# Gated expert loop: six of a pair's fourteen matrix products as one group of 64-row tiles

## The diff under test

In the gated layers the four high-weight products of a pair come first, then the four low-weight products, and the two dispatch products right behind them, ahead of the downward products. The low-weight products and the dispatch products use 64 rows each instead of 128: half 0 on rows 0 to 63 of TensorE, half 1 on rows 64 to 127, in turn. For the low weights this leaves out low weight times low input; for the dispatch products it leaves out rows that the selector has as zero for that half. The GELU layer keeps its full products and its order.

```diff
--- before.py
+++ after.py
@@ -395,33 +395,52 @@
 
                 return 2 * half + p // E
 
-            def product(p, k):
+            def cols(p, half):
+
+                return slice(half * HALF + p // E * CH, half * HALF + (p // E + 1) * CH)
+
+            def high(p, k):
 
                 e, read = p % E, S("gated") if k else S("act_done")
                 before = GBASE[l] if k else base
-                cols = [slice(half * HALF + p // E * CH, half * HALF + (p // E + 1) * CH) for half in range(2)]
                 for half in range(2):
                     if p:
                         pe.wait_ge(read, before + 2 * p + half - 1)
-
-                    nc.tensor.matmul(ps[:, 2 * k + half, :], w_hi[:, e, k, :], x2[:, cols[half]], start=True, stop=False)
+                    nc.tensor.matmul(ps[:, 2 * k + half, :], w_hi[:, e, k, :], x2[:, cols(p, half)], start=True, stop=False)
+
+            def low(p, k):
+
+                e = p % E
                 for half in range(2):
-
-                    nc.tensor.matmul(ps[:, 2 * k + half, :], w_lo[:, e, k, :], x2[:, cols[half]],
-                                     start=False, stop=True).then_inc(S("h2_done") if k else S("h1_done"), 1)
+                    if gelu:
+                        mm = nc.tensor.matmul(ps[:, 2 * k + half, :], w_lo[:, e, k, :], x2[:, cols(p, half)],
+                                              start=False, stop=True)
+                    else:
+                        rows = slice(64 * half, 64 * half + 64)
+                        mm = nc.tensor.matmul(ps[:, 2 * k + half, :], w_lo[rows, e, k, :], x2[rows, cols(p, half)],
+                                              start=False, stop=True, tile_position=(64 * half, 0))
+                    mm.then_inc(S("h2_done") if k else S("h1_done"), 1)
 
             def products(p):
-                product(p, 0)
-                if not gelu:
-                    product(p, 1)
+                for k in range(1 if gelu else 2):
+                    high(p, k)
+                for k in range(1 if gelu else 2):
+                    low(p, k)
 
             def spread(p):
 
                 for half in range(2):
                     if p:
                         pe.wait_ge(S("hid_done"), base + 2 * p + half - 1)
-                    nc.tensor.matmul(ps[:, 4 + half, :], picked(quarter(half, p), p % E), dispT[:],
-                                     start=True, stop=True).then_inc(S("db_done"), 1)
+                    if gelu:
+                        mm = nc.tensor.matmul(ps[:, 4 + half, :], picked(quarter(half, p), p % E), dispT[:],
+                                              start=True, stop=True)
+                    else:
+                        rows = slice(64 * half, 64 * half + 64)
+                        mm = nc.tensor.matmul(ps[:, 4 + half, :],
+                                              pick[rows, quarter(half, p), p % E:p % E + 1].broadcast_to([64, P]),
+                                              dispT[rows, :], start=True, stop=True, tile_position=(64 * half, 0))
+                    mm.then_inc(S("db_done"), 1)
 
             def down(p):
 
@@ -484,9 +503,11 @@
                     pe.wait_ge(S("x2_lo"), 4 * l + 4)
                 if p < pairs:
                     products(p)
+                    if not gelu:
+                        spread(p)
                 if p >= PLAG:
                     down(p - PLAG)
-                if p < pairs:
+                if gelu and p < pairs:
                     spread(p)
 
         def ffn_scalar(act, l):
```

## The program it belongs to

```python
def _L0_ffn_ref(x, gate_w, gate_b, w1, w2, w3):      # L2 and L3 are the same
    logits = jnp.einsum('bsd,de->bse', x, gate_w) + gate_b
    probs = jax.nn.softmax(logits, axis=-1)
    top_probs, top_idx = jax.lax.top_k(probs, 2)
    top_probs = top_probs / jnp.sum(top_probs, axis=-1, keepdims=True)
    dispatch = jnp.sum(jax.nn.one_hot(top_idx, n_experts, dtype=x.dtype) * top_probs[..., None], axis=-2)
    h1 = jnp.einsum('bsd,edh->bseh', x, w1)           # 64 -> 128
    h2 = jnp.einsum('bsd,edh->bseh', x, w2)
    hidden = jax.nn.silu(h1) * h2
    expert_out = jnp.einsum('bseh,eho->bseo', hidden, w3)   # 128 -> 64
    return jnp.einsum('bseo,bse->bso', expert_out, dispatch)
```

## Where the time went without the edit

| what | value |
|---|---|
| time, median of 3 (lowest to highest) | 788.04 us (785.44 to 790.08) |
| the profiled execution: own time, span | 785.1 us, 783.4 us |
| PE busy (matmul) | 696.0 us, 89% of the span |
| DVE, ACT, POOL busy | 65%, 54%, 47% |
| mean granted TensorE clock | 0.935 |
| layer 0's loop, 187 to 290 us: PE busy, DVE, POOL, ACT | 101.05, 84.65, 71.32, 64.92 us of 103; granted clock 0.99 |
| inside it, 210 to 290 us, idle before the group | ACT L529 27.0 us until L410; POOL L571 18.3 until ACT L536; DVE L677 14.3 until L410; PE L407 and L410 0.0 |

### One profiled run, no edit

One profiled execution on the slowest core, in us unless ns is written; L12 is line 12 of the kernel. 1 busy time (PEld: TensorE's weight loads), 2 busy tenths in 40 slices (PEclk: granted clock), 3 DMA queues, 4 the chain that ended last, 5 costly groups with the idle time before them and its releaser, 6 DMA issues. The chain is left out here.

```text
span 783.4 us, 10637 instructions
## 1 busy us (share of the span) xinstructions
PE 696.0 (89%) x2988; PEld 512.5 (65%) x2988; DVE 513.0 (65%) x916; ACT 426.1 (54%) x804; POOL 367.7 (47%) x351
## 2 busy tenths in 40 slices
PE   7899999988999996388898867889999899999996
PEld 4477766656787784265665545668878577788784
DVE  6999998116878875321264454587787724877876
ACT  2652732334666663478367741466666623666663
POOL 5520003230777774202237744057777640477774
PEclk9899999999999999599879999799999967999998
DMA  2020002010000000101130021200000030000001
GB/s 38 1 69 0 1 1 67 1 41 0 1 1 0 1 1 8 21 19 30 39 68 2 0 58 32 47 1 0 1 1 0 1 67 1 0 2 1 0 1 27
DMA packets 33643, 12.74 MB, mean 16 GB/s; under 512 B 18041, under 2 KB 33537, under 8 KB 33601
## 3 DMA queue, kind: packets, MB, share of 16 engines
q1 hardware_dynamic: 32721, 11.42, 6.9%
q10 hardware_dynamic: 880, 0.79, 0.5%
HBM read 9.65 MB, written 0.52 MB: 13 GB/s over the span
## 5 line engine op out<-in xcount | busy, mean ns | idle before, releaser
L571 POOL TENSOR_TENSOR hid_lo<-area,hid_hi 128x512 fp32r<-128x512 f32 x216 | 274.7, 1294 | 147.5 <-ACT hid_hi L536 147.4
L689 DVE TENSOR_TENSOR area<-ps,area 128x512 f32<-128x512 f32 x224 | 144.2, 686 | 31.0 <-PE ps L423 28.4
L529 ACT ACTIVATE area<-ps 128x512 f32<-128x512 f32 x192 | 104.3, 596 | 105.5 <-PE ps L410 105.4
L677 DVE TENSOR_TENSOR area<-ps,area 128x512 f32<-128x512 f32 x192 | 123.7, 686 | 55.9 <-PE ps L410 55.1
L407 PE MATMUL ps<-x,w_hi 128*128 128x512 f32 x416 | 134.6, 404 | 0.1
L536 ACT ACTIVATE hid_hi<-area 128x512 fp32r<-128x512 f32 x224 | 129.7, 632 | 7.7 <-DVE area L689 7.7
L410 PE MATMUL ps<-x,w_lo 128*128 128x512 f32 x416 | 133.1, 401 | 0.0
L1144 DVE SCALAR_TENSOR_TENSOR area<-area 128x256 f32<-128x256 f32 x236 | 109.7, 540 | 0.3
L440 PE MATMUL ps<-hid_hi,dn 128*128 128x512 f32 x224 | 93.9, 419 | 12.7 <-POOL hid_lo L571 11.6
L410 PEld LDWEIGHTS ps<-x,w_lo 128*128 128x128 f32 x416 | 80.0, 192 | 19.3
L407 PEld LDWEIGHTS ps<-x,w_hi 128*128 128x128 f32 x416 | 79.6, 192 | 18.9 <-ACT area L526 0.4
(11 more groups left out here) (291 smaller groups left out, 893.2 us busy)
## 6 DMA issues: line engine op xcount, KB each, us to landing
raw_up<-in_L_ffn_w SPq DMA_DIRECT2D x24, 256.0 KB, 4.3
raw_dn<-in_L_ffn_w SPq DMA_DIRECT2D x6, 256.0 KB, 4.7
raw_up<-in_L_ffn_W SPq DMA_DIRECT2D x2, 256.0 KB, 4.0
out<-X SPq DMA_DIRECT2D x2, 256.0 KB, 3.1
area<-area SPq DMA_DIRECT2D x1, 508.0 KB
area<-area SPq DMA_DIRECT2D x1, 448.0 KB
X<-in_x ACTq DMA_DIRECT2D x1, 256.0 KB, 4.1
X<-in_x SPq DMA_DIRECT2D x1, 256.0 KB, 5.2
```

What stands on the lines that cost most here:

```text
L529: nc.scalar.activation(act_s[:, c % 2, :], ps[:, c % 2, :], ACT.Silu).then_inc(S("act_done"), 1)
L571: nc.gpsimd.tensor_tensor(hid_lo[:, c % NB, :], hid[:, c % NB, :], hid_hi[:, c % NB, :].bitcast(F32), ALU.subtract).then_inc(S("hid_lo"), 1)
L677: nc.vector.tensor_tensor(gated[:, c % NB, :], ps[:, 2 + c % 2, :], act_s[:, c % 2, :], ALU.mult)\
L689: nc.vector.tensor_tensor(hid[:, c % NB, :], ps[:, 4 + c % 2, :], gated[:, c % NB, :], ALU.mult)\
```

## Timing with the edit

The edit cost 1.6% of the run time.

The changed kernel is slower: 800.13 us (797.16 to 803.94, four runs) against 786.74 us (780.75 to 790.08, four runs, three of them those of the table ahead) before, a ratio of 1.0159 with a 95% interval of 1.0112 to 1.0206. The profiled execution has a span of 795.4 us, 12.0 us more than before. Runs more than 1.5% above the fastest of their kernel are left out of the ratios; this touches only the last experiment, and there only the kernel before.

What follows compares the result with a forecast made beforehand. TensorE was taken to bound the gated loops at 3.26 us a pair; after the change a longer chain through VectorE would set 3.16. Over 93 pairs that is -9 us, from 788 to 779 us, 8 times in 10 between 764 and 804.

Steps and rivals of the forecast that it cites:

- row groups that overlap by half: Rival in the gated loops: row groups only partly concurrent, about 800 us; without any overlap 830 us; slower had chance 0.25.
- 93 pairs in steady state: Gated loops: 0.10 us saved on each of 93 pairs, -9 us in sum, with nothing else in the program changing.
- The tiles do run side by side: TensorE, gated loops: six products become three concurrent couples; the rival without concurrency gave 3.71 us a pair, 830 us.
- The price of a change of tile: TensorE, two changes per pair: 0.33 us entering and 0.58 leaving, against 0.233 each, adding 0.10 + 0.35 = 0.45 us.
- the predicted 3.01: TensorE alone, per pair in the gated loops: 3.26 - 0.70 + 0.45 = 3.01 us.
- The predicted gain of 0.10 us a pair: Gated loops, steady state: a pair takes 3.16 us instead of 3.26.
- the chain through VectorE: From VectorE's last multiplication through dispatch, downward, high and low products, silu and back to VectorE: 6.32 us for two pairs, 3.16 for one.
- the 0.70 us that the couples save: TensorE, each pair: six products turned into three concurrent couples save 3 x 0.233 = 0.70 us.

Runs made afterwards that it cites:

- the last experiment: The changed kernel with GpSimd's subtraction alone on 256 of its 512 columns behind the first eight units of each gated layer; 787.44 us, 1.005 of the kernel before.

## Looking back

### Why the prediction was wrong

The prediction was 779 us, 9 us faster; measured were 800.13 against 786.74 us, 13 us slower. The prediction also named about 800 us, for row groups that overlap by half; that the measured time lies there is a coincidence, for the products of a couple start together and overlap fully.

**Main cause: the pair at which the expert index wraps, which the prediction left out.** It said that with 93 pairs in steady state nothing else in the program changes. But at pair 18 of each gated layer the four residual additions on VectorE (0.7 us each) come ahead of the dispatch multiplication of pair 17, which the dispatch products of pair 18 wait for. Before, the downward products stood ahead of the dispatch products and were done in that wait. The change put the dispatch products first, so TensorE stood still for 2.01 us in layer 0, 2.26 us in layer 2 and 2.33 us in layer 3, and the granted clock then fell to 0.5 (1.2 GHz) for some 3 to 7 us. The interval to the next pair went from 4.33, 4.33 and 4.43 us to 6.92, 7.59 and 8.47 us: 9.9 of the 12.0 us between the two profiled executions. In layer 0 the fallen clock is about 1.1 us of the 2.6: from the first high product to the first low one 1.82 us (260.33 to 262.15) where 1.02 is usual, and from there to silu 0.83 (262.98) where 0.53 is usual. Read in the same way, it is 1.6 us in layer 2 and 2.4 us in layer 3, so that about 5 of the 9.9 us are the clock's and the rest the wait's. Two runs show the cause. With only that one pair's dispatch products put back behind its downward products, the wrap intervals were 5.02, 5.18 and 5.37 us, the clock stayed up in all three, and the time was 790.98 us, 1.0064 of before (0.9997 to 1.0131) instead of 1.0159 (1.0112 to 1.0206). With the new order and full 128-row products throughout, the wraps were 5.48, 7.11 and 7.21 us and the time 794.86 us, 1.0119 of before (1.0048 to 1.0191): most of the loss comes without any small tile.

**The tiles do run side by side.** That was assumed, and it holds: with VectorE's dispatch multiplication and GpSimd's subtraction on half of the columns, so that nothing held them, six products took 0.89 us up to the start of the next full one, against 6 x 0.233 = 1.40 us for six full products. The Trainium skill's page "TensorE: Matmul & The Clock Gate", section "Part 3: Packing small matmuls — row/col tiling", says that products with different row groups run concurrently; the trace agrees, with 0.73 us for four.

**The price of a change of tile was mis-sized.** Going in was put at 0.33 us from start to start, and was 0.32 (245.81 less 245.49, the start of the last high product). Coming out was put at 0.58 and is 0.32 in the run with the halved work (226.61 to 226.93), with 0.10 more on the step behind the first full product (243.63 to 243.96 in the changed kernel, 0.33 instead of 0.233) and 0.10 more on the step from the first couple of small products to the second (0.33 too). The 0.58 was read off the kernel before, between a 32-row product and the downward product behind it, as a cost of the change of tile. The weight load of that downward product says otherwise (timeline of the kernel before in layer 1, first the weight load, then GpSimd):

```profile
432.60 0.19 PEld L440 LDWEIGHTS ps<-hid_hi,dn 128*128 128x128 f32 x1 [0.40 <-POOL hid_lo L571]
```

```profile
431.26 2.53 POOL L571 TENSOR_TENSOR hid_lo<-area,hid_hi 128x512 fp32r<-128x512 f32 x2 [1.34 <-ACT hid_hi L536]
```

It had waited for GpSimd's result: two subtractions in 2.53 us, the first of them done near 432.5. With the right prices TensorE alone would need 0.89 + 1.04 + 1.02 = 2.95 us a pair, an estimate that no run reached (the shortest steady interval was 3.08 to 3.10 us). That the predicted 3.01 is so near is luck: 0.26 us too much for coming out stands against two steps of 0.10 us that were left out. The Trainium skill's page "TensorEngine Tiling (Array Packing)", section "Key Properties", says that a change of tiling mode drains TensorE. The trace agrees as far as it goes: each way costs 0.09 us over the usual 0.233. This step was mis-sized, but it is not what made the kernel slower.

**The predicted gain of 0.10 us a pair did not come, because the longest chain was another.** The prediction followed the chain through VectorE and got 3.16 us. It did not follow the one through ScalarE and GpSimd, which also closes over two pairs. In the changed kernel: first low product 242.58, silu 243.11, rounding 244.08 (0.97 later, since both silu of the pair stand ahead of it on ScalarE), GpSimd 244.87 for 2.54 us, downward product of half 1 at 247.47, its second part 0.33 later, the next high product 0.24 later, the low product 1.02 later, at 249.06: 6.48 us for two pairs, 3.24 for one. Measured over 60 intervals it was 3.266 us, against 3.258 before, which is no difference (over an even number of intervals 3.263 and 3.262). Halving GpSimd's columns alone brought 3.186 us, near the 3.16 predicted for the chain through VectorE; halving VectorE's dispatch multiplication as well brought 3.097 us. Small tiles on the four low products alone, with the dispatch products where they had been, put 0.47 us of TensorE's time more into that same GpSimd chain, over two pairs, and brought 3.510 us a pair and 810.4 us, 1.0312 of before. So of the 0.70 us that the couples save, about 0.4 us went into the small tiles' borders and first steps (3.26 - 0.70 + 0.39 = 2.95), and the other 0.3 us turned into waits of TensorE for GpSimd and VectorE. The Trainium skill's page "TensorEngine Tiling (Array Packing)", section "PSUM Bottleneck", says that the copy out of PSUM may become the bottleneck once tiling speeds TensorE up; here the chain that closed the loop went through GpSimd, one step behind the engines that read PSUM, and the one through VectorE came next.

**What is left.** Each gated loop's beginning is 0.8 to 0.9 us longer, because silu of pair 1 waits for four high products instead of two; this is 2.7 us over the three loops, and the other intervals take 0.7 us of it back. With the one pair's dispatch products put back, the wraps still cost 2.5 us more than before. In layer 0 the trace puts that behind the dispatch products: from their start to the next silu it is 2.75 us (257.39 to 260.14) where it was 1.83 (254.10 to 255.93), with the four high products ahead of silu again. No run tried this by itself.

### What to carry to other kernels

When an engine looks full and its work is cut, follow every loop of waits around it, through each engine that hands a buffer back, over as many turns as the buffers allow; here a loop over two turns, through two engines that were 46% and 54% busy over the span (79% and 64% between 210 and 250 us, in layer 0's loop), took the whole gain. Look through the loop for the one turn that is not like the others (a sum read out, an index that wraps) and ask what the new order puts behind the long wait there. And before a gap between two instructions is taken as the price of a switch, look at what the second one's weight load waited for.

### What the runs showed of the hardware

- With VectorE's dispatch multiplication and GpSimd's subtraction halved, six 64-row products of 512 columns on alternating row groups took 0.89 us to the next full product's start, where six full ones take 1.40. Each border cost 0.09 us over the usual step of 0.233, and the step behind the first couple and the one behind the first full product cost 0.10 us more each.
- At the wraps, idle times of TensorE of 1.60 to 2.33 us ahead of a product came twelve times in four kernels (the changed one, the new order with full products, and the two with halved work). Eight of them (1.68 to 2.33 us) went with a fall of the granted clock to 1.2 GHz; four (1.60, 2.06, 2.07 and 2.07 us) did not. So the length of the idle time alone did not decide it. In the nine wraps where TensorE stood still for 0.71 us at most, the clock stayed at 2.4 GHz.
- The fall came between just before work resumed and 2.1 us after it. Where it reached the next pair's products, four high ones took 1.89 us instead of 1.08.
